# Graph network kernel: the second direction's scatter accumulates into one correction table per layer

### What is the reference?

```python
for l in range(L):                       # L = 2
    feats = [_gat(h, ..., rels[r][0], rels[r][1], rels[r][2]) for r in range(R)]   # src->dst and dst->src
    comb = jnp.concatenate([h] + feats, axis=1)
    z = jnp.tanh(comb @ mlp_W1[l] + mlp_b1[l]) @ mlp_W2[l] + mlp_b2[l]
    z = z + h
    h = (z - mu) / jnp.sqrt(var + EPS) * ln_g[l] + ln_b[l]
```

### What does the change do?

There is one correction table per layer, with N + E rows. Direction 0 scatters into it as before. Direction 1 waits until that has landed and then scatters with an addition onto the rows in place; positions that are no end of a run get the index N + position, a spare row of their own. The node stage loads one table and no longer adds two. Only the first N rows of each table are zeroed at the start.

```diff
-        corr_dram = [dram(f"corr_dram{d}", (N, D)) for d in range(2)]
+        corr_dram = [dram(f"corr_dram{l}", (N + E, D)) for l in range(L)]
...
             def body(it, s, c, on):
                 if on(0):
                     hold(sp, "sp", ph["u"], ph.upto("u", c - 1))
-                    for d, to in enumerate((n_f, n_r)):
-                        spread(sp, flat(to[s]), chunk(corr_dram[d], c, D, CN), ph["corr"][s])
+                    spread(sp, flat(n_f[s]), chunk(corr_dram[l][0:N, :], c, D, CN), ph["corr"][s])
...
+        def pool_add(gp, l, limit):
+
+            ph = ATT[l][1]
+            gp.wait_ge(ph["carried"], ph.upto("carried", 1))
+            gp.wait_ge(ATT[l][0]["scattered"], ATT[l][0].upto("scattered", 16 * TE))
+            for t in range(TE):
+                gp.indirect_dma_start(corr_dram[l], bass.IndirectOffsetOnAxis(ap=out_i[1][0:P, t:t + 1], axis=0), G[1][:, t, 0:D], None,
+                                      bounds_check=limit, oob_is_err=True, compute_op=ALU.add).then_inc(ph["scattered"], 16)
...
-                for d in range(2):
-                    pool_scatter(gp, ATT[l][d], corr_dram[d], d, G[d], limit)
+                pool_scatter(gp, ATT[l][0], corr_dram[l], 0, G[0], limit)
+                pool_add(gp, l, limit_all)
                 pool_node(gp, l)
...
-                stt(digit[0:P, :], keep_b[o][0:P, :], float(SKIP), key, ALU.mult, ALU.add)
-                stt(digit[0:P, TE - 1:TE], goes_on[0:P, :], float(SKIP), digit[0:P, TE - 1:TE], ALU.mult, ALU.add)
+                if o:
+                    beyond = matched[0:P, 0:TE]
+                    copy(beyond, position_i[0:P, :])
+                    ts(beyond, beyond, float(N), None, ALU.add)
+                    tt(beyond, beyond, key, ALU.subtract)
+                    tt(digit[0:P, :], beyond, keep_b[o][0:P, :], ALU.mult)
+                    tt(digit[0:P, :], digit[0:P, :], key, ALU.add)
+                    stt(digit[0:P, TE - 1:TE], goes_on[0:P, :], beyond[:, TE - 1:TE], digit[0:P, TE - 1:TE], ALU.mult, ALU.add)
+                else:
+                    stt(digit[0:P, :], keep_b[o][0:P, :], float(SKIP), key, ALU.mult, ALU.add)
+                    stt(digit[0:P, TE - 1:TE], goes_on[0:P, :], float(SKIP), digit[0:P, TE - 1:TE], ALU.mult, ALU.add)
...
                     if on(0):
-                        wait(ph["corr"][s], ph.upto("corr", it * (2 * DIR) + 2 * DIR))
-                        tt(n_f[s], n_f[s], n_r[s], ALU.add)
+                        wait(ph["corr"][s], ph.upto("corr", it * DIR + DIR))
```

More of the change, by code:

```diff
@@ L272, in build @@
                          zc=NCHUNK, sq=NCHUNK, var=NCHUNK, rstd=NCHUNK, h=NCHUNK, rows=NCHUNK,
-                         corr=DIR * NCHUNK, hin=DIR * NCHUNK // 2, store=DIR * NCHUNK // 2))
+                         corr=DIR * NCHUNK // 2, hin=DIR * NCHUNK // 2, store=DIR * NCHUNK // 2))
         HYP = sems("hyp", ("act_asked", "act", "used", "r0", "sq", "x0", "y", "point", "psq", "copied", "pq", "tr", "trc", "mm", "x1", "rows"), ("load", "store", "store2"))
@@ L306, in build @@
         n_h = [area((2 + s) * CN * ROW, CN, D) for s in range(2)]
-        n_f, n_r, n_u, n_z, n_q = ([area(4 * CN * ROW + (2 * k + s) * CN * D, CN, D) for s in range(2)] for k in range(5))
+        n_f, n_u, n_z, n_q = ([area(4 * CN * ROW + (2 * k + s) * CN * D, CN, D) for s in range(2)] for k in range(4))
         x_in = n_f
@@ L489, in _ @@
             sp_table0(sp, 12, NCHUNK)
-            for k, t in enumerate((corr_dram[0], corr_dram[1], agg_dram)):
+            for k, t in enumerate((corr_dram[0][0:N, :], corr_dram[1][0:N, :], agg_dram)):
                 sp_zeros(sp, t)
@@ L571, in _ @@
             pool_constants(gp)
-            limit, limit_e = gp.to_reg(N - 1), gp.to_reg(E - 1)
+            limit, limit_e, limit_all = (gp.to_reg(n - 1) for n in (N, E, N + E))
             for k in range(4):
```

### What does the profiler show before the change?

The page is one execution under the profiler, slowest core; times in us unless marked ns, Lnnn a source line. Parts: engine busy times, 40 slices in busy tenths (PEclk is TensorE's granted clock), DMA queues, the critical chain, the costliest instruction groups (busy, mean ns, idle before and its releaser), DMA issues.

```text
span 8763.9 us, 50769 instructions
## 1 busy us (share of the span) xinstructions
PE 1570.8 (18%) x9173; PEld 1355.9 (15%) x9173; DVE 3867.4 (44%) x7157; ACT 1002.2 (11%) x1628; POOL 4483.7 (51%) x3454
## 2 busy tenths in 40 slices
PE   6032010000404007700041202523151000000000
PEld 5031010000303006600031201423141000000000
DVE  7372835000547006500173502667832226217887
ACT  2010000000101004300010001223241001001231
POOL 4755757788788761188777774100005882550000
PEclk6566565555657557655575656766675555555555
DMA  3042020111110124311111013442053110037003
GB/s 100 4 107 62 2 63 2 29 39 39 28 20 13 16 46 119 98 37 39 38 23 19 13 17 72 121 126 83 18 167 96 41 41 11 12 70 164 17 11 100
DMA packets 394088, 465.39 MB, mean 53 GB/s; under 512 B 303940, under 2 KB 310895, under 8 KB 389004
## 3 DMA queue, kind: packets, MB, share of 16 engines
q1 hardware_dynamic: 230804, 360.59, 15.0%
q0 software_dynamic: 163200, 103.94, 7.3%
HBM read 257.93 MB, written 210.40 MB: 53 GB/s over the span
## 4 chain that ended last, share of the span: by engine, by line
POOL 48%; DVE 21%; issue 17%; PE 7%; DMA 3%; ACT 2%; DVEq 1%; SPq 1%; ACTq 0%; POOLq 0%
POOL corr_dram L558 12%; POOL rec_dram L523 9%; DVE arena L1013 9%; POOL pool_a L527 9%; POOL pool_b L527 9%; POOL arena L527 6%; PE ps L784 5%; POOL agg_dram L558 3%; DVE scratch L1022 3%; PE ps L821 2%; DVE arena L1016 1%; DVE scratch L1167 1%; DVE scratch L1019 1%; DVE small L1022 1%; DMA arena<-gat_table 1%
## 5 line engine op out<-in xcount | busy, mean ns | idle before, releaser
L523 POOL DMA_INDIRECT rec_dram<-scratch,place_i x800 | 971.8, 1215 | 617.1 <-DVEq L1007 328.7
L558 POOL DMA_INDIRECT corr_dram<-arena,out_i x800 | 1021.8, 1277 | 287.3 <-issue 287.3
L1013 DVE TENSOR_TENSOR arena<-pool_a,pool_b 125x640 f32 (+1 forms) x120 | 70.5, 615 | 1697.7 <-DMA pool_b<-gat_table,dst_i 1216.7
L527 POOL DMA_INDIRECT pool_a<-row_table,src_i x200 | 258.9, 1295 | 884.0 <-DMA col_table<-arena 823.3
L589 ACT ACTIVATE tr<-ps 128x250 f32<-128x250 f32 (+1 forms) x1000 | 412.2, 421 | 2322.3 <-PE ps L821 2317.7
L527 POOL DMA_INDIRECT arena<-pair_dram,pair_i x400 | 568.4, 1421 | 161.1 <-issue 146.4
L1013 DVE TENSOR_TENSOR arena<-arena 125x640 f32 (+5 forms) x196 | 221.6, 1131 | 868.7 <-DMA arena<-corr_dram 816.4
L527 POOL DMA_INDIRECT pool_a<-gat_table,src_i x400 | 508.9, 1272 | 139.3 <-issue 121.7
L527 POOL DMA_INDIRECT pool_b<-gat_table,dst_i x400 | 510.2, 1276 | 122.0 <-issue 122.0
L566 POOL TENSOR_TENSOR small<-small,power 125x20 f32<-125x20 f32 x40 | 141.1, 3527 | 769.0 <-DVEq L1007 769.0
L1167 DVE SCALAR_TENSOR_TENSOR scratch<-scratch 125x256 f32<-125x256 f32 (+1 forms) x800 | 362.6, 453 | 137.8 <-DVE place_i L1025 39.3
(11 more groups left out here) (209 smaller groups left out, 5730.1 us busy)
## 6 DMA issues: line engine op xcount, KB each, us to landing
arena<-corr_dram SPq DMA_DIRECT2D x80, 560.0 KB
arena<-in_x SPq DMA_DIRECT2D x60, 560.0 KB
gat_table<-arena SPq DMA_DIRECT2D x40, 700.0 KB
corr_dram<-arena SPq DMA_DIRECT2D x40, 560.0 KB
arena<-row_table SPq DMA_DIRECT2D x40, 560.0 KB
arena<-agg_dram SPq DMA_DIRECT2D x40, 560.0 KB
pair_dram<-arena SPq DMA_DIRECT2D x40, 350.0 KB
rec_dram<-scratch,place_i POOLq DMA_INDIRECT x800
```

The lines of the kernel that those rows point to most:

```text
L523: gp.indirect_dma_start(rec_dram, bass.IndirectOffsetOnAxis(ap=place_i[0:P, t:t + 1], axis=0), rec_v[:, t, :], None, bounds_check=limit, o ...
L527: gp.indirect_dma_start(dst, None, table, bass.IndirectOffsetOnAxis(ap=idx, axis=0), bounds_check=limit, oob_is_err=False).then_inc(signal ...
L558: gp.indirect_dma_start(table, bass.IndirectOffsetOnAxis(ap=out_i[o][0:P, t:t + 1], axis=0), v[:, t, 0:D], None, bounds_check=limit, oob_i ...
L1013: link(V.tensor_tensor(o, x, y, op), w)
```

### How fast was the old version?

| | us |
|---|---|
| median of 3 runs | 8754.7 |
| the profiled execution's own time | 8765.67 |
| its span | 8763.9 |
| GpSimd busy | 4483.7 (51%) |
| VectorE busy | 3867.4 (44%) |
| TensorE busy | 1570.8 (18%) |
| ScalarE busy | 1002.2 (11%) |
| correction scatters, first and last start | 2589.2 and 5372.1 |
| a correction scatter, from issue to landing, min / median / max | 2.5 / 2.7 / 7.8 |

### What did the forecast say?

GpSimd alone was taken to set the end of the scatter. From 8754.7 us, minus 5 (first chunks), plus 5 (wait for landing), plus 20 (accumulation) gave 8775 us, range 8735 to 8980.

### Faster or slower?

The edit cost 4.2% of the run time.

The changed kernel takes 9120.97 us (median of 4 runs, 9114.83 to 9126.36) against 8759.06 us for the kernel before in the same comparison: a ratio of 1.0415, 95% interval 1.0401 to 1.0428, so 362 us slower. The forecast was 8775 us with a range up to 8980 us.

A forecast was written before the change was run, and what follows sets the result against it.

The forecast's parts named there:

- the price of the addition: Second scatter, 400 issues: accumulating estimated to cost 0.05 us more per issue, 20 us in all, though no row shows it.
- the transfer engines' share of 0.11: Scatter stretch: transfer engines busy 0.11 of the time, taken as room for three times the traffic when old rows are read.
- The far case: Second scatter: 0.5 us more per issue gives 8955 us, more if each row's read, addition and write do not overlap.
- What bounds the scatter stretch: Scatter, 5000 to 5370 us: GpSimd alone sets the end, one indirect transfer about every 1.55 us, no other engine busy.
- The node stage gains almost nothing: Node stage: dropped loads and 1.5 us additions lie in slack; only each layer's first chunk gains, about 2.5 us, 5 in all.
- The wait for the first scatter: Before the second scatter: waiting for the first to land, 2.7 us median, costs about 2.5 us a layer, 5 in all.
- The extra VectorE operations in the sort: Sort: four more small VectorE operations, claimed to be hidden, with no time added to the sum.

### Why was the prediction wrong?

**The main cause.** The kernel became 362 us slower because an indirect scatter that adds takes GpSimd 1.98 us an issue where the plain one takes 1.20 us, with 125 rows of 64 values in each, and because GpSimd's issues alone set the end there: no other engine works in the stretches of the second scatter, from 2932 to 3420 us and from 5236 to 5720 us. Against the same kernel with plain issues, the 400 adding ones are 310 us more of busy time, and the idle time before them is 46 us more. With the addition alone taken away, and all else of the change kept, the kernel took 8764.6 us against 8757.9 us before. With the addition alone put into the old arrangement of two tables it took 9119.4 us.

**The step that failed** is the price of the addition, which the prediction put at "0.05 us more per issue, 20 us in all". Against the changed kernel with plain issues it measured 0.775 us more in the issue and 0.114 us more between issues, 0.889 us, 356 us in all: about eighteen times the term in the sum. The rows of the kernel before hold only plain transfers and had no price for this; the prediction said so and then took a small number all the same. What it argued with, the transfer engines' share of 0.11, was the wrong resource: it tells how much room there is for traffic, and the limit was the engine that issues the transfers. Halving the bytes of each row left the issue at 1.98 us, and skipping a fifth of the rows did too. The share did rise, to 0.24; no run shows that this cost anything.

That the forecast of 8775 us lay on the slow side rested on the same guess of 20 us. The direction came out right, but no row had spoken for it, so that was luck.

**The far case** in the prediction, 0.5 us more per issue and 8955 us, put the price on the right term. It was still too small, and the range ended just above it, at 8980 us. An operation for which no row has a price, taken 400 times in a stretch with no slack, calls for a range that scales with the issue's own time: a doubling of 1.2 us, an estimate from the plain issue, would have given 8755 + 480 = 9235 us as the upper end.

**What bounds the scatter stretch** was read rightly: GpSimd alone, one issue after another with nothing else busy. The whole price reached the end of the kernel: taking the addition away shortened issues and idle time by 355.5 us and the kernel by 356.3 us.

**The node stage gains almost nothing** was right. The additions that went, 1.5 us each, lay in time in which VectorE waits for TensorE. In one chunk of the second layer that wait grew from 3.76 to 5.95 us; over the first layer's stage, behind the first chunk, it grew by 27 us, from 80.2 to 107.1 us, where 30 us of additions went. The prediction let only the first chunk of each layer gain, 2.5 us, because its feature load gets ahead by one load. From the first load's issue to the first product the time fell by 2.4 us in the first layer and by 2.5 us in the second. Both stages together became 6.3 us shorter, where about 5 us were foretold.

**The wait for the first scatter** was right too: GpSimd stood idle 2.56 us instead of 0.30 us in the first layer and 2.32 us in the second, 2.3 and 2.0 us more, where 2.5 us a layer were foretold. VectorE had ended its work for this scatter by 2849 us, 80 us earlier, so nothing else held GpSimd. Gain and wait cancel, which the changed kernel with plain issues shows: it takes 1.0009 of the time before, interval 0.9999 to 1.0019.

**The extra VectorE operations in the sort** were foretold to be hidden, and no cost of them is seen: the first correction scatter starts at 2585.0 us in the changed kernel and at 2589.2 us in the one before.

**How the 0.79 us depend on the number of rows.** With 64, 112, 128 or 120 rows in an issue the addition costs 0.49, 0.51, 0.57 and 0.59 us more than a plain scatter; with 125 rows it is 0.79 us. At 125 rows the plain scatter is dear as well: 1.195 us against 0.978 us for 128 rows. The kernel's 125 partitions therefore pay twice. The number of rows alone doesn't put the five counts in order. Their largest divisor up to 16 does, the smaller the dearer: it is 16 for 64, 112 and 128 rows, which rise among themselves with the rows, 15 for 120 and 5 for 125. The Trainium skill, "DMA: Bandwidth & Descriptors", section "Why a DMA increments its semaphore by 16 and not by 1", says that a DMA is spread over the largest number of engines up to 16 that divides the slowest dimension of both its access patterns, which would be 5 for 125 rows. The order of the durations here agrees with that.

The packets in the traces agree as well. The software queue's packets rose from 163200 to 310400 with the 400 adding issues, 368 for each beyond the 48 of a plain one. So an adding issue of 125 rows makes 416 packets: 125 of 256 bytes, one for each row, 16 of 4 bytes, and 275 of 8 bytes. With 120 rows 8 packets of 8 bytes are left, with 64 and 112 rows none, and with 128 rows there are as many as skipped rows, which are packets of 8 bytes too. 275 is 11 times 25, and 8 is 1 times 8, which is what would be left over if 5 of 16 engines took 25 rows each, and 15 of 16 took 8 rows each. That the small packets fill up the other engines is inferred; the traces don't name a packet's engine.

If that is so, the rows on one engine are 4, 7, 8, 8 and 25 for 64, 112, 128, 120 and 125 rows. An estimate from the line through the first and the last of these, 0.49 and 0.79 us: the addition costs about 0.43 us whatever the rows, and 0.014 us more for each row on an engine. At 7 and 8 rows the line gives 0.53 and 0.54 us, and 0.51, 0.57 and 0.59 us were measured. One rival was not tried: 125 is the only odd count and the only one with a small divisor, so a second such count (100 or 127 rows) would be the test.

What stays open: why even an issue of 64 rows, with 80 packets in all, takes 0.49 us longer for adding. The Trainium skill, "GPSIMD Engine Reference", section "When to use GPSIMD", says that one core of a pair writes the read descriptors and the other the write descriptors; an addition that also has to read the old row would lengthen one of the two, but no run here separates them.

### What carries over to other kernels?

Where GpSimd issues indirect transfers back to back and nothing else is busy, the issue's own duration is the cost. Before an option is put on such an issue (an addition, another row count), time one issue with and without it, and don't judge by the bytes or by the transfer engines' share. Look at the slack first: an addition of 1.5 us on an engine that waits 3.8 us for another buys nothing, so moving it onto the engine that sets the end can only lose.

### What did the runs show of the hardware?

- An indirect scatter of 128 rows was issued faster than one of 125: 0.978 against 1.195 us plain, 1.549 against 1.981 us adding. A list padded with indices past the bounds would do for such a kernel; whether that pays off in whole was not tried on real rows. With 128 rows in every correction issue, sending constant rows, the kernel with the addition was still 40 us slower than before (8802.57 against 8762.48 us, one run each).
- The packets of an adding issue don't simply grow with its rows: 416 an issue with 125 rows, 144 with 128 and with 120. A plain issue makes 48 with 125 rows and 32 with the other counts.
- An index past the bounds costs GpSimd the same as a written row: 1981 ns either way in the adding scatter of 125 rows, with 10644 of 50000 rows skipped or none.
- The width of a row didn't matter between 128 and 256 bytes: 1982 and 1981 ns in the adding scatter.
- The adding scatter of 125 rows has more of the gaps of about 2.5 us before an issue than the plain one: 16 of 200 issues in the first layer against 6 in the kernel whose second scatter is plain. With 64 rows there were 4. One of each is the wait for the first scatter. Ten more gaps in each of two layers, about 2.26 us longer than the usual 0.30 us each, are 45 of the 46 us of idle time. Their cause stays open.
